# A selective scan over two channel blocks in one instruction, with the carried state added by GpSimd

## The chip, the cores and the metric

The kernel runs on one core of one Trainium2 chip. The metric is the device time of one execution in microseconds (us). The engines are named as in the profile: PE is TensorE (matmuls), PEld its weight loads, DVE is VectorE, ACT is ScalarE, POOL is GpSimd, SP is SyncE, which issues the transfers. Each engine works through its own instructions in order, and they wait for each other by semaphores.

## The reference

Two layers, each with a mixer and a feed-forward network, run on `x` of 4 sequences x 512 positions x 512 channels. The first mixer is a selective state-space scan, the part that matters here:

```python
def step(state, xs):
    d_t, B_t, C_t, u_t = xs
    dA = jnp.exp(d_t[..., None] * A)
    state = state * dA + (d_t * u_t)[..., None] * B_t[:, None, :]
    y_t = jnp.einsum('ben,bn->be', state, C_t)
    return (state, y_t)
...
_, ys = jax.lax.scan(step, state0, xs)
```

There are 512 channels `e` and 16 states `n`; `d_t`, `B_t`, `C_t` and `u_t` come from small projections of the context. The recurrence runs over the 512 positions, which are columns of a tile here. Then come a gated feed-forward network (called F below), a softmax attention over the context, and a second feed-forward network with ternary weights (L).

## The kernel before

The work is cut into 8 blocks `s` of 256 positions: `s = 0, 2, 4, 6` are the first halves of the four sequences, and `s = 1, 3, 5, 7` the second halves. Channels lie on 128 partitions in four channel blocks `e`; a group `j` holds two of them, `e = 2j` and `e = 2j + 1`. For each block `s` and state `n` the scan goes so:

- ACT writes the decays exp(delta * A) of group `j` into a PSUM bank `DA[j]`, one instruction for each channel block (item `exp`, L795). It waits until the multiply of the state before has read the bank.
- POOL multiplies `du` with the broadcast row of B into one of three buffers `dBu`, 128x1024 for all four channel blocks (item `dbu`, L1272).
- DVE scans (item `S`, L962): one scan of 256 columns for each of the two channel blocks, in place in PSUM. In odd blocks its initial value is a column of `carry`, in even blocks zero. One multiply with the row of C for the whole group follows, 128x512 (L967).
- POOL adds the product into `acc` (item `add`, L1279).

The state that passes from an even block to the odd one is copied by ACT from the last columns of `DA[j]` into `carry` (`keep_state`, L717), just ahead of the next state's decays. The column `delta` of a block is read by the decays and by `du` (DVE, L1010), and `du` has one buffer: it is written for the next block after the last `dbu` of the block before.

Beside the scan of block `s` run the feed-forward networks of earlier blocks. A chunk of one goes PE (L650 to L656), tanh on ACT (L869), two products on DVE (L1113, L1117), a rounding on ACT (L875), the rest of the rounding on POOL (L1285), and back to PE (L674 to L681).

What each engine does when is written out by hand in the table `ORDER`: one list of items for each engine, such as `S3.1/5` (state 3, group 1, block 5). An engine follows its list, so an item that waits holds all that stand behind it.

Of the kernel before, what the change touches and what calls it, by code (L numbers as in the profile page):

```python
# [48 lines left out]
        Fu2/0 Fd0/0 Fg3/0 bc11/1 Fu3/0 Fd1/0 Fg4/0 bdt/2 Fu4/0 Fd2/0 Fg5/0 Fd3/0 Fu5/0 bc12/1 Fd4/0 Fg6/0 Fu6/0 bc13/1 Fd5/0
        bc14/1 Fg7/0 Fu7/0 Fg8/0 Fd6/0 Fu8/0 Fg9/0 bc15/1 Fd7/0 dl0/2 Fu9/0 Fg10/0 Fd8/0 Fu10/0 bc0/2 dl1/2 Fd9/0 Fd10/0  # L50
        bc1/2 bc2/2 xp0/3 y0/1 c0/0 y1/1 c1/0 xp1/3 xa0/0 xa1/0 a0/1 a1/1 at0/1 score/1 bc3/2 at1/1 bc4/2 d0/0 d1/0 bc5/2
        xp2/3 Lg0/0 Lu0/0 Lg1/0 Lu1/0 Lg2/0 h0/1 Lu2/0 Lg3/0 Ld0/0 Ld1/0 Lu3/0 Lg4/0 Lu4/0 Lg5/0 Ld2/0 Lu5/0 Lg6/0 Ld3/0
        h1/1 Ld4/0 Lu6/0 Lg7/0 Lu7/0 Lg8/0 bc6/2 Ld5/0 Lu8/0 Lg9/0 bc7/2 bc8/2 Lu9/0 Ld6/0 Ld7/0 xp3/3 Lg10/0 Lu10/0 Fg0/1
        bc9/2 Ld8/0 Fu0/1 Ld9/0 Ld10/0 Fg1/1 Fu1/1 Fg2/1 bc10/2 Fu2/1 Fd0/1 Fg3/1 Fu3/1 Fd1/1 Fg4/1 Fd2/1 Fu4/1 Fd3/1 Fg5/1
        bc11/2 Fu5/1 bc12/2 Fg6/1 Fd4/1 bc13/2 Fu6/1 Fg7/1 bdt/3 Fu7/1 Fd5/1 Fg8/1 bc14/2 Fd6/1 Fu8/1 bc15/2 Fg9/1 Fu9/1
        Fd7/1 Fg10/1 bc0/3 Fu10/1 Fd8/1 dl0/3 Fd9/1 dl1/3 bc1/3 Fd10/1 y0/2 bc2/3 y1/2 c0/1 c1/1 q/3 xa0/1 k/3 xa1/1 e0/3
        e1/3 a0/2 a1/2 t0/3 d0/1 at0/2 d1/1 at1/2 score/2 e2/3 t1/3 Lg0/1 Lu0/1 Lg1/1 Lu1/1 bc3/3 e3/3 Lg2/1 Lu2/1 h0/2 t2/3
        Ld0/1 Lg3/1 h1/2 Lu3/1 Ld1/1 Lg4/1 t3/3 Lu4/1 bc4/3 bc5/3 xp0/4 Lg5/1 Lu5/1 Ld2/1 Lg6/1 Ld3/1 Lu6/1 xp1/4 Ld4/1
# [1269 lines left out]
```

## Time and profile before

| | |
|---|---|
| time, median of 3 runs | 1360.37 us (1359.25 to 1360.9) |
| time of the profiled execution | 1359.54 us |
| its span, first to last instruction | 1357.8 us |
| DVE busy | 1088.1 us (80% of the span) |
| PE busy | 991.5 us (73%) |
| ACT busy | 792.8 us (58%) |
| POOL busy | 749.6 us (55%) |
| mean granted PE clock | 0.855 |

The profiled execution's own time is 1.7 us above its span, and it lies inside the range of the three runs. The shares are means over stages: the start with its loads, eight blocks of scan with gaps between them, and an end without scan, so they are read by stage below.

### The profile page before, as it was taken

What the parts mean: (1) busy time and instruction counts of PE and PEld (TensorE: products, weight loads), DVE (VectorE), ACT (ScalarE), POOL (GpSimd) and SP (SyncE); (2) the same over time, 40 slices, a digit from 0 to 9 for tenths busy, and PEclk for the clock granted to TensorE, in tenths of its full rate; (3) what the DMA queues carried; (4) which work ended last, traced back from release to release, by engine and by line L of the source; (5) the groups of instructions that cost most, each with busy time, mean ns of one, the idle gap of its engine ahead of it and who ended that gap; (6) DMA issues with size and microseconds to landing.
All of it is one profiled execution on the core that took longest, in us unless ns stands there. A gap on an engine that the chain in (4) does not pass through costs nothing. (4 is left out here: it accounts for less than half of the span.)

```text
span 1357.8 us, 17549 instructions
## 1 busy us (share of the span) xinstructions
PE 991.5 (73%) x5789; PEld 654.1 (48%) x5789; DVE 1088.1 (80%) x1952; ACT 792.8 (58%) x1700; POOL 749.6 (55%) x451
## 2 busy tenths in 40 slices
PE   5271022439768968889479967996789878799998
PEld 3130011227426743666247734674367536566766
DVE  5897998899976997889877987899799878974333
ACT  3698434246765676756855674758666756642252
POOL 0355534458445864479266963685469555960112
PEclk9585555659779988999789987998899889999999
DMA  9224212200000000010100000000000000000000
GB/s 357 92 81 138 61 55 62 62 27 1 31 1 1 32 1 15 1 32 1 32 0 22 12 1 16 1 32 32 1 1 32 1 1 1 16 17 0 1 1 32
DMA packets 20415, 44.31 MB, mean 33 GB/s; under 512 B 2090, under 2 KB 3626, under 8 KB 20324
## 3 DMA queue, kind: packets, MB, share of 16 engines
q1 hardware_dynamic: 20324, 43.18, 9.6%
q8 instruction: 47, 0.77, 0.2%
q14 instruction: 44, 0.36, 0.1%
HBM read 38.98 MB, written 4.19 MB: 32 GB/s over the span
## 5 line engine op out<-in xcount | busy, mean ns | idle before, releaser
L1272 POOL TENSOR_TENSOR dBu<-du,bcs 128x1024 f32<-128x1024 f32 x128 | 308.3, 2414 | 193.5 <-DVE du L1010 123.8
L1279 POOL TENSOR_TENSOR acc<-acc,dBu 128x1024 f32<-128x1024 f32 x128 | 309.2, 2416 | 165.2 <-DVE dBu L967 159.0
L795 ACT ACTIVATE DA<-delta,negA 128x256 f32<-128x256 f32 x512 | 222.5, 468 | 67.8 <-DVE dBu L967 61.0
L1285 POOL TENSOR_TENSOR arena<-arena 128x256 f16<-128x256 f32 (+1 forms) x176 | 121.1, 690 | 228.7 <-ACT arena L875 228.4
L967 DVE TENSOR_TENSOR dBu<-DA,bcs 128x512 f32<-128x512 f32 x256 | 177.1, 692 | 27.4 <-DVE DA L962 0.9
L962 DVE TENSOR_TENSOR_SCAN DA<-DA,carry,dBu 128x256 f32<-128x256 f32 x256 | 178.2, 741 | 12.9 <-POOL dBu L1272 11.2
L962 DVE TENSOR_TENSOR_SCAN DA<-DA,dBu 128x256 f32<-128x256 f32 x256 | 162.9, 681 | 22.8 <-ACT DA L795 12.6
L1113 DVE SCALAR_TENSOR_TENSOR arena<-arena,GU 128x256 f32<-128x256 f32 (+1 forms) x176 | 72.8, 414 | 71.1 <-ACT arena L869 70.7
L875 ACT ACTIVATE arena<-arena 128x256 f16<-128x256 f32 (+1 forms) x176 | 72.1, 411 | 89.8 <-DVE arena L1117 88.9
L569 PE MATMUL M<-low_rows,sel 96*128 96x256 bf16 x256 | 53.9, 300 | 92.8 <-ACT bcs L803 58.5
L803 ACT ACTIVATE bcs<-M 128x512 f32<-128x512 f32 x128 | 74.8, 586 | 61.5 <-PE M L569 44.6
L650 PE MATMUL GU<-tT,wg_sb 128*128 128x256 f16 x352 | 97.3, 276 | 11.6 <-DVE arena L1117 8.9
L655 PE MATMUL GU<-arena,w1q 128*128 128x256 f16 (+1 forms) x352 | 83.5, 277 | 19.2 <-DVE arena L1117 11.0
L652 PE MATMUL GU<-tT,wg_sb 128*128 128x256 f16 x352 | 97.2, 276 | 0.0
L651 PE MATMUL GU<-tT,wg_sb 128*128 128x256 f16 x352 | 97.2, 276 | 0.0
L650 PE MATMUL GU<-tT,wu_sb 128*128 128x256 f16 x352 | 96.1, 273 | 0.0
L652 PE MATMUL GU<-tT,wu_sb 128*128 128x256 f16 x352 | 96.1, 273 | 0.0
L651 PE MATMUL GU<-tT,wu_sb 128*128 128x256 f16 x352 | 96.0, 273 | 0.0
L655 PE MATMUL GU<-arena,w3q 128*128 128x256 f16 (+1 forms) x352 | 83.9, 278 | 0.0
L656 PE MATMUL GU<-arena,w3q 128*128 128x256 f16 (+1 forms) x352 | 83.9, 278 | 0.0
L656 PE MATMUL GU<-arena,w1q 128*128 128x256 f16 (+1 forms) x352 | 83.2, 276 | 0.0
L1117 DVE SCALAR_TENSOR_TENSOR arena<-arena,GU 128x256 f32<-128x256 f32 (+1 forms) x176 | 74.0, 420 | 7.8 <-PE D L681 1.8
(230 smaller groups left out, 2348.9 us busy)
## 6 DMA issues: line engine op xcount, KB each, us to landing
zst<-in_x SPq DMA_DIRECT2D x4, 1024.0 KB, 5.4
x<-in_x SPq DMA_DIRECT2D x8, 512.0 KB, 3.6
out_dram<-x SPq DMA_DIRECT2D x8, 512.0 KB, 2.8
wd_sb<-in_wd SPq DMA_DIRECT2D x1, 2560.0 KB, 24.6
arena<-in_w2T SPq DMA_DIRECT2D x10, 256.0 KB, 2.7
wg_sb<-in_wg SPq DMA_DIRECT2D x1, 2112.0 KB, 12.2
wu_sb<-in_wu SPq DMA_DIRECT2D x1, 2112.0 KB, 18.1
ctx_sb<-in_ctxT SPq DMA_DIRECT2D x4, 512.0 KB, 4.2
```

What stands on the lines that cost most here:

```text
L650: nc.tensor.matmul(GU[c % 2][:, cols], hi, hh[:, d, :], start=(d == 0), stop=False)
L651: nc.tensor.matmul(GU[c % 2][:, cols], hi, hl[:, d, :], start=False, stop=False)
L652: last = nc.tensor.matmul(GU[c % 2][:, cols], lo, hh[:, d, :], start=False, stop=(d == KD - 1))
L655: nc.tensor.matmul(GU[c % 2][0:m, cols], w, dh[:, d, :], start=(d == 0), stop=False)
L656: last = nc.tensor.matmul(GU[c % 2][0:m, cols], w, dl[:, d, :], start=False, stop=(d == KD - 1))
L795: last = nc.scalar.activation(dA[j][:, i, :], delta[s % 2][:, e, :], ACT.Exp, scale=negA[:, e * DS + n:e * DS + n + 1])
L803: nc.scalar.activation(bcs[k % 3][:, :, :], M2, ACT.Copy).then_inc(misc_free[bank], 1)
L962: nc.vector.tensor_tensor_scan(dA[j][:, i, :], dA[j][:, i, :], dBu[k % 3][:, e, :], initial, ALU.mult, ALU.add).then_inc(scan_done, 1)
L967: nc.vector.tensor_tensor(dBu[k % 3][:, 2 * j:2 * j + 2, :], dA[j], c_row, ALU.mult)\
L1272: nc.gpsimd.tensor_tensor(dBu[k % 3][:, :, :], du[:, :, :], b_row, ALU.mult).then_inc(dbu_ready, 1)
L1279: nc.gpsimd.tensor_tensor(acc[:, :, :], acc[:, :, :], dBu[k % 3][:, :, :], ALU.add)\
L1285: nc.gpsimd.tensor_tensor(pl[c % 3][0:m, :], pb[c % 3][0:m, :], ph[c % 3][0:m, :], ALU.subtract)\
```

## The change

The two scans of a group become one scan of 512 columns over both channel blocks, and the multiply waits for this one. So that no state passes from the first channel block to the second, the decay at their border is made zero: ACT writes 1e30 into the first column of `delta` in the odd channel blocks, once in each block `s`, after `du` has read it, and the exponential of 1e30 * A is then 0. One scan has one initial value, so in odd blocks the second channel block gets its carried state in another way: ACT keeps its first decays in `first_dA` (two small exponentials per odd block), and for each state POOL multiplies them with `carry` and adds the product to the first column of the odd channel blocks in `dBu`.

```diff
+                        if n == 0 and j == 0:
+                            act.wait_ge(du_ready, s + 1)
+                            if half:
+                                act.wait_ge(dbu_ready, DS * (s - 1))
+                                for i in range(2):
+                                    e = 2 * i + 1
+                                    last = nc.scalar.activation(first_dA[:, i, :], negA[:, e * DS:(e + 1) * DS], ACT.Exp,
+                                                                scale=delta[s % 2][:, e, 0:1])
+                                last.then_inc(first_ready, 1)
+                                act.wait_ge(first_ready, b + 1)
+                            nc.scalar.activation(delta[s % 2][:, 1:KD:2, 0], halfD[:, 0:2], ACT.Identity, scale=0.0,
+                                                 bias=huge[:, 0:1]).then_inc(huge_set, 1)
+                            act.wait_ge(huge_set, s + 1)
...
-                        for i in range(2):
-                            e = 2 * j + i
-                            initial = carry[:, e, n:n + 1] if half else 0.0
-                            nc.vector.tensor_tensor_scan(dA[j][:, i, :], dA[j][:, i, :], dBu[k % 3][:, e, :], initial,
-                                                         ALU.mult, ALU.add).then_inc(scan_done, 1)
+                        initial = carry[:, 2 * j, n:n + 1] if half else 0.0
+                        flat_dBu = dBu[k % 3][:, 2 * j:2 * j + 2, :].rearrange("p c n -> p (c n)")
+                        nc.vector.tensor_tensor_scan(DA[j][:, :], DA[j][:, :], flat_dBu, initial, ALU.mult, ALU.add)\
+                            .then_inc(scan_done, 1)
...
-                            dve.wait_ge(scan_done, KD * k + 2 * j + 2)
+                            dve.wait_ge(scan_done, 2 * k + j + 1)
...
-                        nc.gpsimd.tensor_tensor(dBu[k % 3][:, :, :], du[:, :, :], b_row, ALU.mult).then_inc(dbu_ready, 1)
+                        ins = nc.gpsimd.tensor_tensor(dBu[k % 3][:, :, :], du[:, :, :], b_row, ALU.mult)
+                        if s % 2 == 0:
+                            ins.then_inc(dbu_ready, 1)
+                        else:
+                            ins.then_inc(carry_step, 1)
+                            pool.wait_ge(carried, kept(s, n, 1))
+                            pool.wait_ge(first_ready, s // 2 + 1)
+                            nc.gpsimd.tensor_tensor(carry_in[:, :, n], first_dA[:, :, n], carry[:, 1:KD:2, n], ALU.mult)\
+                                .then_inc(carry_step, 1)
+                            steps += 2
+                            pool.wait_ge(carry_step, steps)
+                            edge = dBu[k % 3][:, 1:KD:2, 0]
+                            nc.gpsimd.tensor_tensor(edge, edge, carry_in[:, :, n], ALU.add).then_inc(dbu_ready, 1)
```

The table `ORDER` is written anew for all engines: the same items in another order. Of DVE's list a line around the border from block 1 to block 2 shows the kind of edit:

```diff
-        ffend/0 cA/0 head/1 sp1/2 cB/0 conv0/3 sp2/2 y0/1 du/2 y1/1 zn/2 hA/1 xa0/0 zn2/2 hB/1 S0.0/2 conv1/3 S0.1/2 S1.0/2
+        dA/0 S13.1/1 dB/0 S14.0/1 du/2 d0/0 S14.1/1 d1/0 S15.0/1 S15.1/1 S0.0/2 conv0/3 head/1 Lv0/0 S0.1/2 Lv1/0 S1.0/2
```

Three places show what this does to the instructions. The first is DVE at the end of the last scan, block 7; here `DA<-DA,carry,dBu` is the scan and `dBu<-DA,bcs` the multiply. Before:

```order
L962 SCALAR_TENSOR_TENSOR DA<-DA,carry,dBu 128x256 x2
L967 TENSOR_TENSOR dBu<-DA,bcs 128x512
L962 SCALAR_TENSOR_TENSOR DA<-DA,carry,dBu 128x256 x2
L967 TENSOR_TENSOR dBu<-DA,bcs 128x512
L1113 SCALAR_TENSOR_TENSOR arena<-arena,GU 128x256
L1117 SCALAR_TENSOR_TENSOR arena<-arena,GU 128x256
L1039 TENSOR_TENSOR a<-acc,zst 128x1024
```

The same place of DVE now, where the lines are 15 higher:

```order
L977 SCALAR_TENSOR_TENSOR DA<-DA,carry,dBu 128x512
L982 TENSOR_TENSOR dBu<-DA,bcs 128x512
L977 SCALAR_TENSOR_TENSOR DA<-DA,carry,dBu 128x512
L982 TENSOR_TENSOR dBu<-DA,bcs 128x512
L1054 TENSOR_TENSOR a<-acc,zst 128x1024
L1128 SCALAR_TENSOR_TENSOR arena<-arena,GU 128x256
L1132 SCALAR_TENSOR_TENSOR arena<-arena,GU 128x256
```

Each pair of scans has become one of twice the columns, and the output product `a<-acc,zst` stands ahead of a feed-forward chunk instead of behind it; 70 items of DVE's list follow the last scan in both tables.

The second place is POOL in the last states of block 7; `arena<-arena` is the feed-forward rounding. Before:

```order
L1272 TENSOR_TENSOR dBu<-du,bcs 128x1024
L1279 TENSOR_TENSOR acc<-acc,dBu 128x1024
L1285 TENSOR_TENSOR arena<-arena 128x256 x2
L1272 TENSOR_TENSOR dBu<-du,bcs 128x1024
L1279 TENSOR_TENSOR acc<-acc,dBu 128x1024
L1285 TENSOR_TENSOR arena<-arena 128x256
L1279 TENSOR_TENSOR acc<-acc,dBu 128x1024 x2
```

The same place of POOL now:

```order
L1307 TENSOR_TENSOR acc<-acc,dBu 128x1024
L1313 TENSOR_TENSOR arena<-arena 128x256
L1288 TENSOR_TENSOR dBu<-du,bcs 128x1024
L1295 TENSOR_TENSOR carry_in<-first_dA,carry 128x2
L1300 TENSOR_TENSOR dBu<-dBu,carry_in 128x2
L1313 TENSOR_TENSOR arena<-arena 128x256
L1307 TENSOR_TENSOR acc<-acc,dBu 128x1024
L1313 TENSOR_TENSOR arena<-arena 128x256
L1307 TENSOR_TENSOR acc<-acc,dBu 128x1024
```

Behind each large product of an odd block stand two instructions of 128x2, and the scan of that state is released by the second of them.

The third place is ACT at the start of block 7, where the first decays of the block are made; `carry<-DA` is `keep_state` and `head_sd` a square root. Before:

```order
L809 ACTIVATE acc<-u,halfD 128x256 x4
L707 ACTIVATE head_sd<-head_va 128x4
L845 ACTIVATE arena<-M 128x512
L717 ACTIVATE carry<-DA 128x2
L795 ACT_TABLE_LOAD
L795 ACTIVATE DA<-delta,negA 128x256 x2
```

The same place of ACT now:

```order
L824 ACTIVATE acc<-u,halfD 128x256 x4
L714 ACTIVATE a<-x_0,head_nshift,head_rs 128x512 x2
L860 ACTIVATE arena<-M 128x512 x2
L795 ACT_TABLE_LOAD
L795 ACTIVATE first_dA<-negA,delta 128x16 x2
L799 ACTIVATE delta<-halfD,huge 128x2
L719 ACTIVATE carry<-DA 128x2
L810 ACTIVATE DA<-delta,negA 128x256 x2
```

The table load, the two small exponentials and the write of 1e30 stand ahead of the first decays, and the table load now waits for `du` of the same block; it stands so in blocks 1, 5 and 7, while in block 3 the small exponentials need no table load. In even blocks only the write of 1e30 is new.

## Rows read from the trace of the kernel before

**Rows 1.** Windows: stretch, us, busy PE, PEld, DVE, ACT, POOL (instructions), PEclk, DMA, GB/s.

```profile
0.00:1202.00 1202.00, 846.04 (x4818) 554.94 (x4819) 1024.60 (x1802) 739.52 (x1593) 719.92 (x412) 0.84 0.11 36
1202.00:1358.00 156.00, 145.44 (x973) 99.17 (x971) 63.47 (x151) 53.23 (x107) 29.69 (x40) 0.99 0.02 8
```

**Rows 2.** Windows: scan of block 0, of block 1, and the gap to block 2.

```profile
51.00:207.00 156.00, 48.81 (x119) 21.59 (x119) 141.09 (x187) 96.19 (x205) 78.84 (x31) 0.59 0.25 76
228.00:351.00 123.00, 70.25 (x426) 47.74 (x427) 113.61 (x183) 55.93 (x124) 78.90 (x41) 0.75 0.10 29
351.00:373.00 22.00, 14.52 (x41) 7.93 (x39) 19.85 (x44) 16.63 (x27) 7.03 (x3) 0.67 0.14 48
```

**Rows 3.** Windows: last 61 us of the scans of blocks 1, 3, 5, 7, 6.

```profile
290.00:351.00 61.00, 55.28 (x374) 39.45 (x375) 56.31 (x95) 37.58 (x87) 52.41 (x30) 0.89 0.00 1
584.00:645.00 61.00, 56.04 (x377) 39.00 (x374) 54.12 (x92) 33.95 (x78) 55.00 (x33) 0.97 0.06 18
874.00:935.00 61.00, 60.91 (x440) 44.83 (x441) 57.59 (x102) 36.69 (x89) 51.40 (x33) 1.00 0.05 18
1143.00:1204.00 61.00, 51.32 (x375) 36.97 (x376) 57.10 (x98) 33.86 (x82) 59.12 (x36) 0.97 0.06 18
1009.00:1070.00 61.00, 61.00 (x455) 45.30 (x453) 57.32 (x103) 41.82 (x115) 59.46 (x38) 1.00 0.05 19
```

**Rows 4.** The scan's line: one scan's ns (least/median/most) without and with carry.

```profile
L962 DVE TENSOR_TENSOR_SCAN DA<-DA,dBu x256: 659/675/699, 51.3 to 1069.3; 128x256 f32<-128x256 f32 x128
L962 DVE TENSOR_TENSOR_SCAN DA<-DA,carry,dBu x256: 726/739/758, 228.0 to 1200.6; 128x256 f32<-128x256 f32 x128
```

**Rows 5.** Timeline of DVE in blocks 6 and 7: start us, length us.

```profile
1058.83 0.42 DVE L1117 SCALAR_TENSOR_TENSOR arena<-arena,GU 128x256 f32<-128x256 f32 x1
1059.17 1.27 DVE L962 TENSOR_TENSOR_SCAN DA<-DA,dBu 128x256 f32<-128x256 f32 x2
1060.55 0.69 DVE L967 TENSOR_TENSOR dBu<-DA,bcs 128x512 f32<-128x512 f32 x1
1061.15 1.27 DVE L962 TENSOR_TENSOR_SCAN DA<-DA,dBu 128x256 f32<-128x256 f32 x2
...
1163.73 1.39 DVE L962 TENSOR_TENSOR_SCAN DA<-DA,carry,dBu 128x256 f32<-128x256 f32 x2
1165.22 0.69 DVE L967 TENSOR_TENSOR dBu<-DA,bcs 128x512 f32<-128x512 f32 x1
1165.83 1.39 DVE L962 TENSOR_TENSOR_SCAN DA<-DA,carry,dBu 128x256 f32<-128x256 f32 x2
```

**Rows 6.** POOL: rounding group (busy us, mean ns), then timelines with the idle before.

```profile
L1285 POOL TENSOR_TENSOR arena<-arena 128x256 f16<-128x256 f32 x168 | 115.3, 688 | 223.3 <-ACT arena L875 222.9
...
1.02 0.12 POOL L1255 MEMSET sel<- 96x32 bf16 x1
1.38 0.29 POOL L1257 TENSOR_SCALAR_AFFINE_SELECT ident<-ident 128x128 f32<-128x128 f32 x1 [0.24 <-POOL sel L1255]
...
1166.20 2.35 POOL L1272 TENSOR_TENSOR dBu<-du,bcs 128x1024 f32<-128x1024 f32 x1 [0.17 <-POOL acc L1279]
```

**Rows 7.** Timelines where a block starts: DVE and POOL, block 6; ACT, block 7.

```profile
951.71 1.22 DVE L1010 TENSOR_TENSOR du<-delta,u 128x1024 f32<-128x1024 f32 x1
953.01 4.66 POOL L1272 TENSOR_TENSOR dBu<-du,bcs 128x1024 f32<-128x1024 f32 x2 [14.61 <-DVE du L1010]
955.45 1.28 DVE L962 TENSOR_TENSOR_SCAN DA<-DA,dBu 128x256 f32<-128x256 f32 x2 [2.52 <-POOL dBu L1272]
...
1085.17 0.17 ACT L717 ACTIVATE carry<-DA 128x2 f32<-128x2 f32 x1 [0.68 <-DVE delta L1004]
1085.36 1.28 ACT L795 ACT_TABLE_LOAD   x1
1086.66 0.87 ACT L795 ACTIVATE DA<-delta,negA 128x256 f32<-128x256 f32 x2
```

**Rows 8.** Waits over the whole span: us in total, times, longest.

```profile
DVE DA L962 <- POOL dBu L1272: 21.0, 18, 2.6
```

More of the change, by code:

```diff
@@ L49 @@
[L49 to L58, printed above, removed]
@@ new lines @@
+        Ld9/1 Fg1/2 Ld10/1 Fu1/2 bc11/3 bc12/3 Fg2/2 Fu2/2 Fg3/2 Fu3/2 Fg4/2 Fd0/2 Fu4/2 bc13/3 Fd1/2 Fg5/2 bc14/3 Fd2/2
+        xp2/4 Fu5/2 Fg6/2 Fd3/2 xp3/4 Fu6/2 Fg7/2 Fu7/2 Fd4/2 bc15/3 Fd5/2 Fg8/2 Fd6/2 Fu8/2 Fd7/2 Fg9/2 bdt/4 Fu9/2 Fg10/2
+        dl0/4 Fu10/2 Fd8/2 y0/3 y1/3 Fd9/2 dl1/4 bc0/4 Fd10/2 xp0/5 bc1/4 bc2/4 c0/2 a0/3 c1/2 a1/3 xa0/2 at0/3 xa1/2
+        score/3 at1/3 bc3/4 xp1/5 xp2/5 d0/2 d1/2 h0/3 Lg0/2 h1/3 bc4/4 Lu0/2 bc5/4 Lg1/2 xp3/5 Lu1/2 bc6/4 Lg2/2 Lu2/2
+        Ld0/2 Lg3/2 Ld1/2 Lu3/2 bc7/4 Lg4/2 Lu4/2 Lg5/2 Lu5/2 Ld2/2 Lg6/2 Lu6/2 bc8/4 Ld3/2 Lg7/2 Lu7/2 Ld4/2 Ld5/2 Lg8/2
@@ new lines @@
+        Ld1/3 t3/5 Lg5/3 Lu5/3 xp0/6 Ld2/3 Lg6/3 Lu6/3 xp1/6 Ld3/3 Lg7/3 Ld4/3 Lu7/3 Lg8/3 Ld5/3 Lu8/3 Ld6/3 Lg9/3 Lu9/3
+        Lg10/3 bc8/5 Lu10/3 Ld7/3 bc9/5 Fg0/4 bc10/5 Ld8/3 Fu0/4 Fg1/4 Fu1/4 bc11/5 Ld9/3 Fg2/4 Ld10/3 Fu2/4 xp2/6 Fg3/4
+        bc12/5 Fu3/4 Fd0/4 Fg4/4 Fu4/4 Fd1/4 Fg5/4 xp3/6 Fu5/4 bc13/5 Fd2/4 Fg6/4 Fu6/4 Fd3/4 bc14/5 Fg7/4 Fd4/4 Fu7/4
+        bc15/5 Fd5/4 Fg8/4 Fu8/4 Fd6/4 Fg9/4 Fu9/4 Fg10/4 Fd7/4 Fd8/4 xp0/7 Fu10/4 Fd9/4 bdt/6 dl0/6 Fd10/4 bc0/6 dl1/6
+        bc1/6 y0/5 y1/5 bc2/6 xp1/7 xp2/7 c0/4 c1/4 a0/5 a1/5 xa0/4 xa1/4 at0/5 score/5 at1/5 d0/4 bc3/6 d1/4 Lg0/4 Lu0/4
@@ L237 @@
     "SP": """
-        first/0 ctxload/0 zload/0 ffload0/0 ffload1/0 ffload2/0 wvload/0 x1load/0 abs1/0 abs0/0 wqload/0 abs2/0 abs3/0
-        abs4/0 abs5/0 ctxload/1 abs6/0 abs7/0 abs8/0 abs9/0 abs10/0 abs11/0 abs12/0 abs13/0 abs14/0 abs15/0 abs16/0 abs17/0
-        abs18/0 tern1/0 tern0/0 tern2/0 tern3/0 x1load/1 tern4/0 tern5/0 tern6/0 tern7/0 tern8/0 tern9/0 tern10/0 tern11/0
+        first/0 ctxload/0 zload/0 ffload0/0 ffload1/0 ffload2/0 wvload/0 x1load/0 abs0/0 abs1/0 wqload/0 abs2/0 abs3/0
@@ L293, in xattn_ffn_kernel @@
         sel = sb("sel", [96, 2 * DS], BF16)
-        one = sb("one", [P, 1])
+        one, huge = sb("one", [P, 1]), sb("huge", [P, 1])
         tsum = sb("tsum", [P, len(TERNARY)])
@@ L934, in _ @@
                 step(nc.vector.memset(one[:, :], 1.0))
+                step(nc.vector.memset(huge[:, :], 1e30))
                 step(nc.vector.memset(tsum[:, :], 0.0))
@@ L1263, in _ @@
                     pool.wait_ge(pool_const, 5 + j)
+                steps = 0
                 for kind, n, s in orders["POOL"]:
```

352 lines of the change are left out of this document (178 added, 174 removed).

## Prediction

> **What bounds the kernel now.** I read the windows first, cut at the last scan. Up to 1202 us DVE is busy for 1024.6 us of 1202, PE for 846.0, POOL for 719.9; behind it, PE is busy for 145.4 us of 156 and DVE for 63.5 [rows 1]. So the end is PE's, with no scan in it, and in both written orders the same 70 items of DVE follow the last scan. What the change gives or costs is decided before 1202 us, and I carry the end over as it is.
>
> Inside that stretch one share hides three situations. In block 0, DVE is busy for 141.1 us of 156 and PE for 48.8; in block 1 it is 113.6 of 123 against 70.3 [rows 2]. There DVE alone sets the pace. Then I looked at the last 61 us of five scans, where states and feed-forward chunks lie densest [rows 3]: DVE is busy for 54 to 58 us, but PE for 51 to 61 and POOL for 51 to 60. In blocks 5 and 6 PE has no idle time at all, and in block 7 POOL is busy for 59.1 us of 61. The reader is to see there that DVE has no lead over the others: time taken off it is partly taken up by PE, and time put on POOL is not free. Last I read the waits: the scan waited for POOL's product 18 times, 21.0 us in all, at most 2.6 us [rows 8], and a start of a block shows such a wait, 2.52 us behind `du` [rows 7]; there are seven starts behind a gap, so most of the 21.0 us lies at starts and POOL's product comes early enough inside the blocks.
>
> **The scans.** There are 512 before, 256 of them without a carried state (median 675 ns) and 256 with one (739 ns) [rows 4]; 256 remain. Two that follow each other overlap: the pair lasts 1.27 us without carry and 1.39 with it [rows 5], so the second scan adds 1.27 - 0.675 = 0.595 us, or 1.39 - 0.739 = 0.65 us. What does the second 256 columns add when they belong to the same instruction? The trace has scans of one length only. Bounds: at most the whole 0.595 us, so that nothing is saved without carry; at least what other work of DVE needs for 256 columns. That work gives 0.34 us from start to start for 256 columns (1058.83 to 1059.17) and 0.60 for 512 (1060.55 to 1061.15) [rows 5], so 0.26 us for 256 columns and 0.08 for each instruction. At the lower bound a scan would last 0.675 + 0.26 = 0.94 us and each pair would save 0.33. I take the upper end less the cost of one instruction as other instructions have it: 0.595 - 0.07 = 0.53 us. That is the row of the operation itself, and 0.53 is just twice 0.26, as if each column took two steps. A merged scan then lasts 0.675 + 0.53 = 1.20 us without carry and 0.739 + 0.53 = 1.27 with it; it saves 0.07 and 0.12 us. A loss is excluded, since nothing in the rows makes a column dearer in a longer instruction. Sum: 128 x 0.07 + 128 x 0.12 = 9.0 + 15.4 = 24.3 us of DVE's time. The multiply needs both halves already before, so no reader waits longer for a first half.
>
> The Trainium skill (Perfetto Trace Analysis, section Optimizing Scalar/DVE Operations) puts the overhead of a DVE instruction at about 60 ns on SBUF and 125 ns on PSUM and says that grouping into larger operations helps where the engine is saturated. By its PSUM figure the 256 instructions less would be an estimated 32 us. The rows show about 0.08 us for operations that read PSUM too, so the sum above stays at 24.3.
>
> **How much of it arrives.** By block: 32 pairs each, so block 0 frees 2.2 us, block 1 3.8, blocks 2, 4 and 6 together 6.7, blocks 3 and 5 together 7.7, block 7 3.8. Blocks 0 and 1, paced by DVE, pass on all: 6.0. In blocks 2 to 6 about half of the scan lies in the dense stretch where PE is as full as DVE, so I count half of 14.4: 7.2. This half is my choice; the ends are nothing and all. In block 7 POOL is the fuller engine, and I count nothing.
>
> **What POOL pays.** For each of the 64 states of odd blocks it gets two instructions of 128x2 and a wait for its own completion between. None as small stands in the trace. Nearest rows: a rounding of 256 columns takes 0.69 us and a product of 1024 takes 2.35; the line through them leaves 0.13 us at no columns. A fill of 96x32 took 0.12 us; a wait for its own instruction before cost 0.17 and 0.24 us [rows 6]. So 0.11 + 0.17 + 0.11 = about 0.4 us a state; bounded below by 0.24 (the wait with two starts hidden) and above by 0.69 + 0.24 + 0.69 = 1.6 us, as if each were a rounding. I take 0.4, by the fill. On POOL that is 26 us in all, and behind the pair wait its next `add` and roundings, which PE needs. In the dense stretches POOL has 61 - 52.4 = 8.6, 6.0, 9.6 and 1.9 us free in blocks 1, 3, 5, 7 [rows 3], and 9, 10, 8 and 10 products start there: the extra is 3.6, 4.0, 3.2 and 4.0 us. Only block 7 is over, by 2.1 us. Elsewhere the idle time of POOL covers it; without that cover it would be 64 x 0.4 = 26 us.
>
> **What the starts pay.** The first decays of a block now wait for `du`. Before, `du` was followed by POOL's product, and the scan started 2.52 us after it [rows 7]. In an even block the write of 1e30 (0.17 us as the copy of `carry`) and two decays (0.87 us) fit under that, even behind a table load of 1.28 us; nothing is charged. In odd blocks 1, 5 and 7 the table load now stands behind `du`: 0.1 + 1.28 + two small exponentials 0.33 + write 0.2 + copy 0.2 + 0.87, with two waits of 0.05, is 3.1 us instead of 2.52; POOL's product with its pair takes 0.08 + 2.35 + 0.4 = 2.8 and is under it. About 0.6 us for each odd start, 2.4 for four. Queued behind on ACT are copies and normalisations that PE waits for, but PE is half idle in a gap: 14.5 us of 22 [rows 2].
>
> **The new order.** Mostly it swaps neighbours. At the border of blocks 1 and 2 it puts `du` four scans ahead of the new block, so POOL's product is there in time; DVE idled 22 - 19.9 = 2.1 us in that gap [rows 2]. I count 2.0 gained. The memset of the constant and ACT's 8 writes go unnoticed.
>
> Sum, against the profiled execution's own 1359.54 us (0.8 below the median of the three, 1360.37, so the two are one number at this precision): - 6.0 - 7.2 + 2.1 + 2.4 - 2.0 = - 10.7, so **1349 us**.
>
> **Rivals.**
> - *All of it arrives.* For it: DVE is the busiest engine up to the last scan [rows 1], and a new order may move chunks out of the dense stretches into their emptier halves. Against: PE at 61 of 61 us. 1359.5 - 24.3 + 2.4 - 2.0 = 1336 us.
> - *Nothing past block 1 arrives.* PE sets blocks 2 to 6. For it: [rows 3]; against: PE has idle time in the gaps and in the first halves. - 6.0 + 2.1 + 2.4 leaves 1358 us, no change.
> - *Slower: POOL's pair is dear.* Place: the dense stretches of the odd blocks. At 1.0 us a state the pairs there take 9, 10, 8 and 10 us against the free time above, over by 0.4, 4.0, 0 and 8.1: 12.5 us. Each odd start pays 0.6 more: 4.8. What still arrives is 2.2 + 3.8 + 3.3 (half of 2, 4, 6) + 1.9 (half of 5) = 11.2, and 2.0 at the border. 1359.5 + 12.5 + 4.8 - 13.2 = 1364 us. At the bound of 1.6 us, over by 5.8, 10, 3.2 and 14.1, 33.1 us, and starts 7.2, with 2.2 + 3.3 + 2.0 arriving: 1392 us. It decides from about 0.85 us a state. For it: POOL at 59.1 of 61; against: the fill's 0.12 us.
> - *Slower: the new order.* An item that waits holds its list; 3 us of new waits in each of six blocks, 18 us on top of 1349, give 1367 us. No row speaks for it; against it, the item sets of each block stay nearly the same.
>
> **How the numbers follow.** Likeliest case, half arriving, 1343 to 1356 us: 0.40. All arriving, 1332 to 1343: 0.20. Nothing past block 1: 0.14. A dear pair: 0.17. A worse order: 0.09. Faster by over 0.2% (2.7 us, about what a measurement of this kernel can tell from no change) is the first two, 0.60; within it the third, 0.14; slower the last two, 0.26. The range leaves out a tenth of the case of all arriving and two thirds of the slower ones, since a dear pair reaches up to 1392: 1333 to 1366 us, which holds 0.40 + 0.18 + 0.14 + 0.09 = 0.81.
>
> **What would show it.** In the changed profile: scans of 128x512 with 1.20 us and 1.27 us (0.94 would mean 256 x 0.26 = 67 us more freed and a faster kernel); POOL's pair at 0.4 us, its small instructions at 0.1; the scan's waits for `dBu` still near 21 us and at starts, not inside odd blocks; odd starts 3.1 us behind `du`; DVE busy some 25 us less in all, of which half turns into idle time in the dense stretches. If the pair takes over 0.85 us, or the waits of the scan for POOL grow by more than 15 us, the prediction is wrong and the kernel is likely slower.

## The result and the profile after

The changed kernel takes 1369.28 us (median of 3 runs, 1369.01 to 1370.25) against 1360.37 us before: a ratio of 1.006 with a 95% interval of 1.0041 to 1.008. It is slower by 8 to 9 us, where 1349 us and a faster kernel had been predicted, and it lies above the predicted range. The profiled execution took 1369.28 us with a span of 1367.5 us.

The scans did what the prediction expected. From the page of the changed kernel, its groups of instructions (busy time in us, mean ns of one, then the idle time ahead of them in us and what ended most of it):

```profile
L977 DVE TENSOR_TENSOR_SCAN DA<-DA,carry,dBu 128x512 f32<-128x512 f32 x128 | 164.3, 1284 | 10.6 <-POOL dBu L1300 9.0
L977 DVE TENSOR_TENSOR_SCAN DA<-DA,dBu 128x512 f32<-128x512 f32 x128 | 156.6, 1224 | 13.7 <-POOL dBu L1288 7.2
```

A scan of 512 columns lasts 1.22 us without and 1.28 us with a carried state, where a pair lasted 1.27 and 1.39 [rows 5]. The scan waits for POOL 9.0 + 7.2 = 16.2 us in all, 21.0 before [rows 8]. POOL's small instructions, by their line:

```profile
L1295 POOL TENSOR_TENSOR carry_in<-first_dA,carry x64: 188/198/644, 220.3 to 1205.1; 128x2 f32<-128x2 f32 x64
L1300 POOL TENSOR_TENSOR dBu<-dBu,carry_in x64: 197/197/710, 220.8 to 1205.4; 128x2 f32<-128x2 f32 x64
```

and POOL's timeline of one state of block 7, `arena<-arena` being the rounding behind the pair (start in us, duration, what it waited for):

```profile
1148.25 2.36 POOL L1288 TENSOR_TENSOR dBu<-du,bcs 128x1024 f32<-128x1024 f32 x1
1150.57 0.20 POOL L1295 TENSOR_TENSOR carry_in<-first_dA,carry 128x2 f32<-128x2 f32 x1
1150.84 0.20 POOL L1300 TENSOR_TENSOR dBu<-dBu,carry_in 128x2 f32<-128x2 f32 x1
1150.99 1.37 POOL L1313 TENSOR_TENSOR arena<-arena 128x256 f16<-128x256 f32 x2
```

From 1150.57 to 1150.99 the pair takes 0.42 us of POOL. The windows, cut at the last scan, answer to [rows 1]: time in the window, then busy time (and count) of PE, PEld, DVE, ACT and POOL, the granted clock and the DMA columns.

```profile
0.00:1209.80 1209.80, 843.71 (x4805) 553.37 (x4806) 1013.27 (x1547) 735.81 (x1603) 743.07 (x540) 0.84 0.11 36
1209.80:1367.50 157.70, 148.02 (x986) 102.54 (x984) 63.61 (x151) 55.19 (x109) 29.34 (x39) 0.97 0.02 8
```

DVE has 11.3 us less to do up to the last scan, and yet the last scan ends 7.8 us later; the end without scan is 2 us longer. The mean granted clock of PE is the same, 0.854 against 0.855. So I cut DVE's timelines at the first scan of each block and behind its last multiply (a gap below zero is an overlap):

```
                 first   sum of 8 scan   gaps ahead of block                          sum of   behind the
                 scan    stretches       1     2     3     4     5     6     7        gaps     last scan   span
before            51.3   1006.1          20.7  21.7  20.7  25.0  18.6  19.7  18.3     144.8    155.6       1357.8
changed kernel    56.7    995.5          32.2  -0.1  19.6  29.2  25.8  26.6  24.5     157.7    157.5       1367.5
```

The scan stretches take 10.6 us less, and the gaps 12.9 us more; the first scan starts 5.4 us later. At the start of block 3 the changed kernel is 2.7 us ahead (515.1 against 517.8 us), at that of block 6 it is 11.8 us behind (967.3 against 955.5). The gap ahead of block 5 shows how, in windows that begin at the same time in both kernels, first before, then after:

```profile
789.20:807.80 18.60, 10.05 (x31) 5.10 (x29) 13.43 (x29) 13.94 (x24) 6.44 (x3) 0.72 0.00 0
```

```profile
789.20:814.90 25.70, 17.38 (x81) 10.03 (x79) 15.49 (x33) 20.79 (x39) 8.89 (x9) 0.87 0.00 1
```

The timeline of DVE in this gap, before and then in the changed kernel:

```profile
802.42 1.22 DVE L1010 TENSOR_TENSOR du<-delta,u 128x1024 f32<-128x1024 f32 x1
807.22 0.69 DVE L1146 TENSOR_TENSOR x<-M,x 128x512 f32<-128x512 f32 x1 [3.58 <-PE M L611]
807.83 1.39 DVE L962 TENSOR_TENSOR_SCAN DA<-DA,carry,dBu 128x256 f32<-128x256 f32 x2
```

```profile
789.22 0.41 DVE L1128 SCALAR_TENSOR_TENSOR arena<-arena,GU 128x256 f32<-128x256 f32 x1
...
792.62 1.23 DVE L1054 TENSOR_TENSOR a<-acc,zst 128x1024 f32<-128x1024 f32 x1 [2.54 <-POOL acc L1307]
793.77 0.41 DVE L1128 SCALAR_TENSOR_TENSOR arena<-arena,GU 128x256 f32<-128x256 f32 x1
...
808.28 1.23 DVE L1025 TENSOR_TENSOR du<-delta,u 128x1024 f32<-128x1024 f32 x1
814.42 0.75 DVE L1090 SCALAR_TENSOR_TENSOR arena<-M,head_rs,bvo 128x512 f32<-128x512 f32 x1 [4.92 <-PE M L595]
815.09 1.28 DVE L977 TENSOR_TENSOR_SCAN DA<-DA,carry,dBu 128x512 f32<-128x512 f32 x1
```

Two feed-forward chunks (L1128) now lie in the gap, `du` comes 5.9 us later than before (808.28 against 802.42 us), and behind it an attention product waits 4.92 us for PE with the scan behind it, where an addition waited 3.58 us before. So of the 7.3 us by which this scan starts later, 5.9 lie ahead of `du` and 1.4 behind it. Chunks have moved into the gaps ahead of blocks 3 (four, three of them ahead of `du`), 4 (two) and 7 (one) too. Whether that is what the change costs, or what its instructions made necessary, the profile alone can't say.

### The profile page after: what moved, and what is told of

The parts are those of the page before. It is cut to its first block and busy times, and to the rows that moved or that the text cites. A ratio compares the mean times of both kernels' runs of the same rounds, so it can differ in the third digit from the quotient of the medians.

```text
span 1367.5 us, 17505 instructions
## 1 busy us (share of the span) xinstructions
PE 991.7 (73%) x5789; PEld 655.9 (48%) x5789; DVE 1076.9 (79%) x1697; ACT 791.0 (58%) x1712; POOL 772.4 (56%) x579
## 5 line engine op out<-in xcount | busy, mean ns | idle before, releaser
L977 DVE TENSOR_TENSOR_SCAN DA<-DA,carry,dBu 128x512 f32<-128x512 f32 x128 | 164.3, 1284 | 10.6 <-POOL dBu L1300 9.0
L977 DVE TENSOR_TENSOR_SCAN DA<-DA,dBu 128x512 f32<-128x512 f32 x128 | 156.6, 1224 | 13.7 <-POOL dBu L1288 7.2
L1128 DVE SCALAR_TENSOR_TENSOR arena<-arena,GU 128x256 f32<-128x256 f32 (+1 forms) x176 | 73.0, 415 | 102.4 <-ACT arena L884 102.0
L657 PE MATMUL GU<-arena,w1q 128*128 128x256 f16 (+1 forms) x352 | 86.3, 283 | 14.3 <-DVE arena L1132 7.3
L884 ACT ACTIVATE arena<-GU,ghalf 128x256 f32<-128x256 f32 x88 | 41.1, 467 | 84.3 <-PE GU L654 84.0
L658 PE MATMUL GU<-arena,w1q 128*128 128x256 f16 (+1 forms) x352 | 86.2, 283 | 0.0
L657 PE MATMUL GU<-arena,w3q 128*128 128x256 f16 (+1 forms) x352 | 85.5, 281 | 0.0
L658 PE MATMUL GU<-arena,w3q 128*128 128x256 f16 (+1 forms) x352 | 85.2, 280 | 0.0
## 6 DMA issues: line engine op xcount, KB each, us to landing
wg_sb<-in_wg SPq DMA_DIRECT2D x1, 2112.0 KB, 11.8
```

Of the source, the lines that this page charges most:

```text
L657: nc.tensor.matmul(GU[c % 2][0:m, cols], w, dh[:, d, :], start=(d == 0), stop=False)
L658: last = nc.tensor.matmul(GU[c % 2][0:m, cols], w, dl[:, d, :], start=False, stop=(d == KD - 1))
L977: nc.vector.tensor_tensor_scan(DA[j][:, :], DA[j][:, :], flat_dBu, initial, ALU.mult, ALU.add)\
```

## The experiments

Each time is a median, with its ratio to the kernel before run on the same chip (1359.7 to 1361.0 us). "Old order" is the table `ORDER` of before, "new order" that of the changed kernel.

### The change in the old order, and the order without the change

```diff
  # e1: the changed kernel's instructions, ORDER of before, du/1 right behind the last scan of block 0
- S15.1/0 t3/1 tern14/0 tern15/0 du/1 head/0
+ S15.1/0 du/1 t3/1 tern14/0 tern15/0 head/0
  # e2: before's instructions, ORDER of the changed kernel
  # e3: ORDER of before as it is, one scan and the wait for du in even blocks only (no pair)
  # e4: as e1 without POOL's pair (it leaves out the carried state of the odd channel blocks in odd blocks)
```

> The changed instructions in the written order of before; one item moves: du of block 1 stands right behind the last scan of block 0, because the first decays of block 1 now wait for it. Theory A (the instructions gain, the new order loses): the merged scans measured 1.223 and 1.283 us, so 128 x 0.05 + 128 x 0.11 = 20 us of VectorE's time are freed, about half arrives, and the starts take 2 to 3 us back: 1347 to 1357 us, clearly faster than before and over 10 us faster than the changed kernel. Theory B (the instructions themselves lose, through the pair on GpSimd and the wait for du at the starts): within 4 us of the changed kernel's 1369 us, or slower.

> The instructions of before in the written order of the change; nothing else is changed. Theory A: the order alone costs what the instructions save and the loss on top of it: 1375 to 1392 us. Theory B: the order is neutral or better and the instructions cost the loss: 1352 to 1363 us.

> Merged scans in even blocks only, odd blocks as before with two scans each; so no pair on GpSimd and no small exponentials, but the write of 1e30 and the wait for du in even blocks. Written order of before, unchanged. Theory A: 128 x 0.05 = 6.4 us of VectorE's time freed, some of it arrives: 1353 to 1359 us. Theory B, if the wait for du at the starts is the cost: 1361 to 1368 us; if only the pair is: as theory A.

> As the first run (merged scans in all blocks, written order of before), but without the pair of small instructions on GpSimd: the odd channel blocks get no carried state in odd blocks, a part of the computation that is left out. Against the first run it prices the pair. Theory A: the pair measured 0.43 us a state on GpSimd and only block 7 lacks room for it: 0 to 4 us faster than the first run. Theory B with the pair as the cost: 10 us or more faster than the first run.

Measured: e1 1382.6 us, ratio 1.0152 (1.013 to 1.0174); e2 1385.74 us, 1.0171 (1.0147 to 1.0196); e3 1371.53 us, 1.0069 (1.0051 to 1.0087); e4 1370.4 us, 1.0062 (1.0043 to 1.0081). So neither half of the change is good alone: the instructions cost 21.6 us in the old order, the order costs 24.7 us with the old instructions, and together they cost 8 to 9. Read the other way, the changed instructions take 13.3 us less in the new order than in the old one, and in the new order they gain 1385.74 - 1369.28 = 16.5 us against the old instructions. The two belong to each other, and a price found in one order doesn't hold in the other. In the old order POOL's pair is worth 1382.6 - 1370.4 = 12.2 us, and e3, without a pair but with the wait at four starts, still loses 10.5 us, more than either theory had given it.

### The wait for `du` at the starts

```diff
  # e5: before, with du/1 moved as in e1 and one wait more
                         if n == 0:
                             act.wait_ge(delta_ready, s + 1)
+                        if n == 0 and j == 0:
+                            act.wait_ge(du_ready, s + 1)
  # e11: e5, e12: e1, each with 1 to 4 items of ACT's list ahead of the first decays at the 7 starts, as in
- exp0.0/3 c0/1 exp0.1/3 acc0/3 c1/1
+ c0/1 acc0/3 c1/1 exp0.0/3 exp0.1/3
```

> The kernel before, with one wait more: the first decays of each block wait for du. No merged scan, no write of 1e30, no pair; the order of before with du of block 1 right behind the last scan of block 0, as in the first run. Theory W (the wait at the starts holds ScalarE's list, in which copies stand that TensorE and then VectorE need before the first scan): the gaps grow as in the first run, by 16 to 22 us: 1376 to 1384 us. Theory O (each written order fits its own durations only, and any other durations in it cost 10 us or more, whatever they are): also slower, but by no certain amount, 1368 to 1376 us.

> The run with the wait for du alone (1375.4 us), with one thing changed in ScalarE's list: at each of the seven starts the first decays move behind two to four items that do not need them (copies, the start value of the sum, a normalisation, the copy of the first row of B and C in block 4). Theory H (the wait costs because it holds those items, which the gap's other chain needs): most of the 14.4 us comes back: 1361 to 1367 us. Theory D (the decays themselves come too late for the first scan): 1372 to 1378 us.

> The first run (merged scans in all blocks, order of before, 1382.6 us) with the same move in ScalarE's list. Theory H: 8 to 14 us come back, 1369 to 1375 us, near the changed kernel's 1369.3 with its wholly new order. Theory D: 1379 to 1386 us.

Measured: e5 1375.36 us, 1.0099 (1.0076 to 1.0122); e11 1358.2 us, 0.9991 (0.9974 to 1.0008); e12 1362.74 us, 1.0023 (1.0006 to 1.0039). The wait, with the move of one `du` that it needs, costs 14.4 us, and all of it is gone when the items that stood behind it stand ahead. (What moving these items gives without the wait was not run.) e5 lies at the upper end of theory O's range and just below theory W's; e11 and e12 took more back than theory H had given them. e12 is the whole change in the old order: it takes 2.1 us more than before, but 6.5 us less than the changed kernel, so moving a few items of ACT's list was worth more here than the whole new order. The first start of an odd block with attention beside it, block 3, shows how. ACT, then DVE, in e1:

```profile
511.55 1.28 ACT L795 ACT_TABLE_LOAD   x1 [3.09 <-DVE du L1025]
...
513.92 0.87 ACT L810 ACTIVATE DA<-delta,negA 128x256 f32<-128x256 f32 x2
...
517.81 0.57 ACT L860 ACTIVATE arena<-M 128x512 f32<-128x512 f32 x1
```

```profile
510.18 1.22 DVE L1025 TENSOR_TENSOR du<-delta,u 128x1024 f32<-128x1024 f32 x1
...
523.78 0.69 DVE L1161 TENSOR_TENSOR x<-M,x 128x512 f32<-128x512 f32 x1 [7.00 <-PE M L613]
524.39 1.28 DVE L977 TENSOR_TENSOR_SCAN DA<-DA,carry,dBu 128x512 f32<-128x512 f32 x1
```

and the same before:

```profile
512.75 0.57 ACT L845 ACTIVATE arena<-M 128x512 f32<-128x512 f32 x1
```

```profile
507.50 1.21 DVE L1010 TENSOR_TENSOR du<-delta,u 128x1024 f32<-128x1024 f32 x1
...
517.24 0.69 DVE L1146 TENSOR_TENSOR x<-M,x 128x512 f32<-128x512 f32 x1 [1.24 <-PE M L611]
517.85 1.39 DVE L962 TENSOR_TENSOR_SCAN DA<-DA,carry,dBu 128x256 f32<-128x256 f32 x2
```

The decays are written by 514.8 us in e1, but the scan starts at 524.4. Between them lies a ring through three lists: ACT's copy (L860) stands behind the decays and comes 5.1 us later than before (`du` itself 2.7 us later), PE's projection (L613) needs the copy, DVE's addition (L1161) waits 7.00 us for PE, and the scan stands behind the addition. From `du` to the scan it is 14.2 us where it was 10.3. PE's rows show a second part of it, e1 first, then before:

```profile
515.36 3.78 PE L622 MATMUL M<-ctx_sb,wq_sb 128*128 128x512 f32 x4 [2.02 <-ACT arena L860]
518.93 4.81 PE L613 MATMUL M<-arena 128*128 128x512 f32 x8
```

```profile
513.53 3.67 PE L611 MATMUL M<-arena 128*128 128x512 f32 x8 [0.32 <-ACT arena L845]
```

The same eight matmuls take 4.81 us instead of 3.67. From 512 to 518 us the granted clock was 0.50 in e1, the lower level of 1.2 GHz, and 0.98 before; from 505 to 512 us it had been 0.50 in both, with PE busy for 3.19 us in e1 and for 4.49 before. So here PE not only waited for ACT's copies, it also went on at the lower clock. e5, with the wait alone, shows this start with 3.67 us for the eight matmuls and 11.8 us from `du` to the scan; the rest of e1's 14.2 comes with its other instructions, of which the small exponentials and the write of 1e30 stand ahead of the decays.

Cut like the table above, e5's gaps are 8.5 us longer than before, nearly all of it ahead of blocks 1 to 4, and its scan stretches 7.9 us, 5.1 of them in block 6; e11 takes back both. The ring explains the gaps; what lengthens the later scan stretches stays open. ACT waited in all, by its waits in e1:

```profile
ACT delta L799 <- DVE du L1025: 17.6, 4, 6.1
ACT L795 <- DVE du L1025: 8.0, 3, 3.1
ACT first_dA L795 <- DVE du L1025: 6.0, 1, 6.0
```

31.6 us in eight waits. The changed kernel has two of them left, 2.0 and 1.2 us: its new order keeps ACT busy with other items until `du` is there.

### The scan of state 0 as before

From state 1 on the constant can be written behind the first decays, and nothing waits for `du`.

```diff
  # e6: old order; e7: even blocks only; e8: new order
  # e9: e6 without POOL's pair (it leaves out the carried state of the odd channel blocks in odd blocks)
- if n == 0 and j == 0:    # huge into delta
+ if n == 1 and j == 0:
...
- if s % 2 == 0:           # POOL's pair
+ if s % 2 == 0 or n < 1:
```

> Merged scans in all blocks from state 1 on; state 0 keeps two scans per group, so that the write of 1e30 and the small exponentials come one state later, when du has long been written, and no start waits. The pair on GpSimd stays for states 1 to 15 of odd blocks. Order of before, unchanged. Theory W: the 16 to 20 us of the gaps come back against the first run's 1382.6 us: 1361 to 1367 us. Theory O: durations and places differ as much as in the first run, 1375 to 1385 us.

> Merged scans in even blocks only and from state 1 on: no pair, no small exponentials, no wait for du at any start. Order of before, unchanged. Theory W: only the gain of the shorter scans is left, 120 x 0.05 = 6 us of VectorE's time, of which a third to all arrives: 1354 to 1360 us. Theory O: as the even-only run with its wait, 1368 to 1374 us.

> The changed kernel with its own order, merged scans from state 1 on, so no start waits for du. Theory W: in this order ScalarE waited only 3 us in all for du, so little is to be had, and state 0 pays 16 x 0.05 to 0.11 us more: 1366 to 1371 us. Theory O: another shift of durations, 1375 us or more.

> As the run with merged scans from state 1 on in the order of before (1367.7 us), but without the pair on GpSimd: the odd channel blocks get no carried state in odd blocks for states 1 to 15, a part of the computation that is left out. If the prices add up (wait 14.4, pair 12.2, merged scans -5.0 us), only the merged scans are left: 1354 to 1358 us. If the pair was dear only together with the wait at the starts: 1362 to 1368 us.

Measured: e6 1367.73 us, 1.004 (1.0023 to 1.0057); e7 1357.01 us, 0.9974 (0.9958 to 0.9989); e8 1379.55 us, 1.0132 (1.0105 to 1.0159); e9 1350.09 us, 0.9931 (0.991 to 0.9952). Of the kernels here that leave nothing out, e7 is the only one whose interval lies below the kernel before: without a pair and without a wait the merged scans give a gain, 3.9 us for the 120 pairs of even blocks from state 1 on, and e9, which merges those of odd blocks too, 10.6 us, some 4 us more than the prices from the runs before had added up to. Against e9 the pair of e6 costs 17.6 us by the medians, 14.8 by the two ratios. e6 is within 1 us of theory W's range; e8 came out as theory O, not W: the new order is worth little with other instructions than its own.

### What the pair costs

```diff
  # e10: e6, the pair works on tiles of its own, and dBu is released ahead of it (the carried state is left out as in e9)
- ins = nc.gpsimd.tensor_tensor(dBu[k % 3][:, :, :], du[:, :, :], b_row, ALU.mult)
+ nc.gpsimd.tensor_tensor(dBu[k % 3][:, :, :], du[:, :, :], b_row, ALU.mult).then_inc(dbu_ready, 1)
...
- nc.gpsimd.tensor_tensor(edge, edge, carry_in[:, :, n], ALU.add).then_inc(dbu_ready, 1)
+ nc.gpsimd.tensor_tensor(edge_in[:, :, n], carry_in[:, :, n], carry_in[:, :, n], ALU.add).then_inc(carry_step, 1)
  # e14: e6, the products once for all states of an odd block, so one small instruction a state
+ if n == 1:
+     nc.gpsimd.tensor_tensor(carry_in[:, :, :], first_dA[:, :, :], carry[:, 1:KD:2, :], ALU.mult)
  # e15: the changed kernel in its new order without the pair (the carried state is left out as in e4)
```

> As the run with merged scans from state 1 on in the order of before (1367.7 us), but the pair works on tiles of its own: GpSimd spends the same time on it, while VectorE's scan is released by the large product, ahead of the pair. The odd channel blocks get no carried state in odd blocks for states 1 to 15, a part of the computation that is left out. Theory T (the pair costs GpSimd's time, which the sums and roundings behind it lose): 1364 to 1369 us, as with the true pair. Theory L (the pair costs because the product is released 0.4 us later): 1354 to 1359 us, as without it.

> As the kernel that merges the scans from state 1 on in the old order (1367.7 us), but the products of first decay and carried state are made in one POOL instruction per odd block, so that each state has one small add on POOL instead of a product and an add that waits for it; the whole reference is computed. Theory T (the price is POOL's time, 0.42 us a state with the pair, 17.6 us of the kernel's time in all): with about 0.2 us a state some half of it goes, so 1357 to 1361 us. Rival P (any step on POOL between product and scan costs, whatever its length): within 3 us of 1367.7.

> The changed kernel in its own order, without POOL's two small instructions a state (64 states), so the carried state of the odd channel blocks is left out of the computation. Theory T (the pair costs POOL's time, and PE waits for the roundings behind it, in any order that has the same dense stretches): 12 to 18 us less than the changed kernel's 1369, so 1351 to 1357 us, and fewer waits of PE for POOL's roundings. Rival N (the new order was written around the pair and covers it): within 3 us of the changed kernel, 1366 to 1370 us, so that all of its loss is the wait for du and the longer gaps.

Measured: e10 1366.66 us, 1.0043 (1.0027 to 1.0059); e14 1359.68 us, 0.9999 (0.9986 to 1.0012); e15 1370.37 us, 1.0083 (1.0055 to 1.0112). e10 has the scan released ahead of the pair and is no faster than e6, so the price is not that the scan gets `dBu` later: it is POOL's time. e14, with about half of it and nothing left out, saves 8 of the 17.6 us. Where the time goes, the scan stretches of the odd blocks tell: in e6 those of blocks 1, 3, 5 and 7 are 2.1, 3.5, 0.1 and 7.4 us longer than in e9. (The first scan, ahead of any pair, starts 3.5 us later in e6 too; that is not the pair's.) Late behind the pair is, among others, the rounding that PE waits for. PE's waits in e6, then in e9:

```profile
PE D L676 <- POOL arena L1324: 11.1, 9, 4.7
PE D L681 <- POOL arena L1324: 7.6, 10, 2.8
```

```profile
PE D L676 <- POOL arena L1312: 7.6, 5, 3.3
PE D L681 <- POOL arena L1312: 4.7, 6, 1.7
```

They are 6.4 us longer with the pair. In e14 they are about as long as in e6 (10.6 and 7.1 us), so the waits alone don't account for its 8 us; by which way POOL's time reaches the end of the kernel is not shown.

In the new order the same pair costs nothing that the times can tell: e15 is not faster than the changed kernel. Its six runs spread from 1366.71 to 1375.29 us, so a few us either way stay open, but not 12 to 18. PE's waits say the same, in the changed kernel and in e15:

```profile
PE D L681 <- POOL arena L1313: 9.1, 8, 1.9
```

```profile
PE D L681 <- POOL arena L1301: 8.7, 8, 1.9
```

So the theory that had explained the old order, and by which e15 should have taken 1351 to 1357 us, fails for the kernel that was to be explained. There the wait for `du` is 3.2 us of ACT's time and the pair costs nothing that shows; by elimination the loss is in the order itself, which cost 24.7 us with the old instructions (e2).

### What in the new order loses

```diff
  # e16: 32 products that waited 0.3 us or more for tanh change places with the next item, as in
- Lv4/0 zn/2 Lv5/0 y0/1
+ zn/2 Lv4/0 y0/1 Lv5/0
  # e17: at the start of block 0; e18: e16 and e17
- zn2/0 sp1/0 sp2/0 du/0 wmax0/0 conv3/1 gate/0 S0.0/0 S0.1/0
+ zn2/0 wmax0/0 sp1/0 sp2/0 du/0 conv3/1 S0.0/0 gate/0 S0.1/0
  # e19: three items behind the first scan of blocks 4, 5 and 6, as in
- du/5 at0/4 S0.0/5 S0.1/5
+ du/5 S0.0/5 at0/4 S0.1/5
```

All four are edits of DVE's list alone, in the changed kernel.

> The changed kernel with one edit in DVE's list: 32 feed-forward products that waited 0.3 us or more for ACT's tanh, 31 us in all, change places with the item behind them. Theory D (these waits hold scans that could run, and make the later starts of blocks 4 to 6): some half of the 31 us or more goes from the time, 1350 to 1358 us. Rival F (the waits show where the chain through PE and ACT is the bound, and the item put ahead only fills them): within 4 us of the changed kernel's 1369.

> The changed kernel with one edit in DVE's list at the start of block 0: the weight maximum of 7.5 us (wmax0) stands ahead of the softplus, where DVE waits for ACT, instead of between du and the first scan, and the gate product of 1.2 us behind the first scan. Theory D0 (the first scan is late because these items hold it): the first scan starts near 50 us instead of 56.5, and the whole takes 5 to 7 us less, 1362 to 1364 us. Rival (the later parts wait for something else, the loads or PE): first scan earlier, time within 2 us of 1369.

> The changed kernel with both edits of DVE's list, the 32 products one place later and the items at the start of block 0. Both theories: the sum of the two gains, 1344 to 1352 us, a kernel that computes the whole reference and beats the kernel before. By the rivals: 1362 to 1369 us.

> The changed kernel with three items of DVE's list moved behind the first scan of their block: the attention products that stand ahead of it at blocks 4 and 5 (they wait 1.58 and 4.92 us for PE) and a convolution of 1.2 us at block 6. Theory G (an item that waits for PE holds the first scan, and with it the block): the first scans start 2, 5 and 1 us earlier, and the time is 6 to 9 us less, 1360 to 1363 us. Rival B (the states are bound further down by the feed-forward chain, and what a start gains is lost within its block): within 3 us of the changed kernel, 1366 to 1372 us.

Measured: e16 1402.93 us, 1.031 (1.0293 to 1.0328); e17 1371.15 us, 1.0074 (1.0061 to 1.0088); e18 1403.5 us, 1.0312 (1.0296 to 1.0329); e19 1378.94 us, 1.013 (1.011 to 1.015). No edit that puts a scan ahead gained anything, and two lost more than either theory allowed: with 32 products one place later it is 33.6 us more, and with three items behind a first scan 9.7 us. In e17 the first scan starts 3.6 us earlier, its block takes 3.9 us longer, and the scans of blocks 1 to 7 and the end are as long as in the changed kernel, to 0.1 us. Its DVE timeline shows why:

```profile
53.06 1.23 DVE L979 TENSOR_TENSOR_SCAN DA<-DA,dBu 128x512 f32<-128x512 f32 x1 [4.33 <-ACT DA L812]
...
58.19 1.23 DVE L979 TENSOR_TENSOR_SCAN DA<-DA,dBu 128x512 f32<-128x512 f32 x1 [1.97 <-ACT DA L812]
```

The scan that was put ahead waits for decays, which ACT's list has behind two groups of normalisations. In e19 the first scan of block 5 waits for its decays as well, and the attention product comes behind it:

```profile
818.24 1.29 DVE L979 TENSOR_TENSOR_SCAN DA<-DA,carry,dBu 128x512 f32<-128x512 f32 x1 [5.30 <-ACT DA L812]
819.64 0.69 DVE L984 TENSOR_TENSOR dBu<-DA,bcs 128x512 f32<-128x512 f32 x1
820.25 0.74 DVE L1092 SCALAR_TENSOR_TENSOR arena<-M,head_rs,bvo 128x512 f32<-128x512 f32 x1
```

It had ended at 815.17 us in the changed kernel and ends at 820.99 here. But not all of this is the edit's. 3.4 us of it, and of the 9.2 us by which e19's span is longer, stand ahead of the first item that was moved, most of them in block 2. PE there in e19, then in the changed kernel:

```profile
428.67 6.23 PE L597 MATMUL M<-wvo,tT 128*128 128x512 f32 x8 [1.96 <-DVE arena L1092]
```

```profile
428.06 3.70 PE L595 MATMUL M<-wvo,tT 128*128 128x512 f32 x8 [0.48 <-DVE arena L1090]
```

The same eight matmuls take 2.5 us longer, at a granted clock of 0.79 against 0.93 from 424 to 440 us, with no difference in the lists so far. Behind the moved product of block 5 the lag has only grown from 3.4 to 4.0 us; behind the moved convolution of block 6 it goes from 4.6 to 8.2. So e19 shows that nothing was gained, but not that the attention product costs 9.7 us. e16 lengthened the scan stretches by 28.4 us: there the feed-forward chain loses more by being served later than the scan gains by being served earlier. What is not settled is which part of the new order costs the 14.5 us of blocks 3 to 5: the items shifted into the gaps are the place, but no edit tried here took it back.

## Why the prediction was wrong

- **The scans: right, but DVE was not freed by as much.** 1.22 and 1.28 us against a forecast of 1.20 and 1.27, and 128 x 0.05 + 128 x 0.11 = 20 us of DVE against 24.3. The second 256 columns add 1.224 - 0.675 = 0.55 us. The Trainium skill (Perfetto Trace Analysis, section Optimizing Scalar/DVE Operations) puts the overhead of a DVE instruction on PSUM at about 125 ns, by which an estimated 32 us would have gone. The runs show 0.05 and 0.11 us for each instruction less: two scans in a row took 1.27 us and not 2 x 0.675, so they already overlapped. DVE's busy time fell by 11.2 us in all (1088.1 to 1076.9), not by the 25 that were to show it: its other instructions took some 8 us more. In e9 it fell by 21.4.
- **How much arrives: right in kind.** Merging alone, without wait and pair, gave 10.6 us of about 19 (e9), near the half that was chosen; that it was half is luck, as the half was a choice. In the old order with the wait it was 1370.4 - 1375.36 = -5.0 us (e4 against e5).
- **What the starts pay: failed.** They were priced at 0.6 us for each odd start, 2.4 us in all, by the chain from `du` to the first decays, and "Queued behind on ACT are copies and normalisations that PE waits for, but PE is half idle in a gap" put the rest at nothing. It cost 14.4 us (e5) in the order that was used for that sum. The row that it stood on has PE busy for 14.5 us of 22, so idle for a third. PE's idle time in a gap is not cover: at block 3 PE idles because it waits for those copies, and the scan stands behind what PE gives; e11 takes all of it back. And the 2.52 us from the end of `du` to the scan was one start, that of block 6. It was the same at blocks 0 and 7, but 4.2 to 14.8 us at blocks 1 to 5, so something else ended last there, at blocks 3 and 5 an addition that waited for PE. In e5 the gaps grew ahead of blocks 1 to 4, by 1.5 to 2.5 us each, and by 0.1 us or less ahead of blocks 5 to 7.
- **What POOL pays: the size right, its share wrong.** 0.42 us a state against 0.4. But "Elsewhere the idle time of POOL covers it", with 2.1 us left over in block 7, was read from sums over 61 us [rows 3]; in the old order 12 to 18 us arrive. The cover held in block 5 (0.1 us, e6 against e9), not in blocks 1 and 3 (2.1 and 3.5), and block 7 paid 7.4. Idle time of a window that falls at other moments than the pair didn't cover it. In the new order nothing that shows arrives (e15), so this step would have been right there, for a reason it didn't give.
- **The new order: failed, and for the kernel as it was changed this is the step that decided.** "Mostly it swaps neighbours", and 2.0 us gained; with the old instructions it costs 24.7 us (e2). The border from block 1 to block 2 did what was said: its gap is gone, and the changed kernel is level with before at block 2 and 2.7 us ahead at block 3. But the gaps ahead of blocks 4 to 7 grew by 24.5 us, while the scan stretches of blocks 3 to 7 shrank by 13.6. The rival "the new order", which was given 1367 us and 0.09 with "No row speaks for it", was the nearest; its 18 us were a guess, and that they come near is luck. What speaks for it stood in the order, not in the profile: one to three chunks of feed-forward ahead of `du` at blocks 3, 4, 5 and 7. That these chunks are the cause is not shown.
- **The dear pair** failed as a rival in the size that it gave (it decides from 0.85 us a state): 0.42 us was enough to cost 12 to 18 us in the old order.
- **The signs of being wrong** did not show: the pair stayed under 0.85 us, and the waits of the scan for POOL fell from 21.0 to 16.2 us. They watched the rival of the dear pair alone, and the loss came elsewhere.
- **The end** carried over as it is: 2 us longer.

The sum with measured terms, in the old order: 14.4 (wait) + 12.2 (pair) - 5.0 (merging) = 21.6 us, which is e1 by construction of the differences; the new order takes 13.3 of these back. By the other way, order first, it is 24.7 (order) - 16.5 (instructions) = 8 to 9 us, where the prediction had - 2.0 and - 8.7. The prediction priced the instructions in the old order and the order by its swaps, and the two can't be added: the order costs 24.7 us with the old instructions and gives 13.3 with the new.

## What to carry to other kernels

In a kernel with a hand-written list for each engine, a new wait is priced by everything that its list holds behind it and by the ring through the other lists, not by the chain to the instruction that it guards; see first whether those items can stand ahead, which here was worth 17 to 20 us (e11, e12). Idle time summed over a window is no proof that an added instruction is covered: what counts is whether it falls between that instruction and the next one that another engine waits for. And where a change comes with a new order, ask what stands between the end of one stage and the start of the next in each list: put the instructions alone into the old order, and the order alone under the old instructions, before adding terms.

## What the runs showed of the hardware

- A scan along 512 columns of a PSUM bank takes 1.224 us, of 256 columns 0.675 us: 0.55 us for 256 columns more, about twice the 0.26 us of the other operations [rows 5]. As two instructions in a row the pair takes 1.27 us, so the second one's own start costs only 0.05 us.
- GpSimd's smallest products and sums, 128x2, take 0.20 us each, and a dependent pair with its wait 0.42 us behind a product of 2.36 us. That is cheap, and yet 60 or 64 of them were worth 12 to 18 us in one order and nothing that shows in another.
- The same eight fp32 matmuls of 512 columns took 3.70 us in one run and 6.23 us in another at the same place (block 2), with a granted clock of 0.93 and 0.79 around them. So 2.5 us between two runs of this kernel came from there, and not from an edit.
